# Joint gather table and a forward scan in the first phase of a four-layer graph network

## Chip, cores and metric

The kernel runs on one core of one Trainium2 chip. The metric is the device time of one execution in microseconds; a lower number is better. The core has TensorE (PE), VectorE (DVE), ScalarE (ACT), GpSimd (POOL) and SyncE (SP); DMAs are issued by SP, ACT and POOL and carried out by 16 DMA engines.

## What is computed

50,000 nodes with 128 features (x), 25,000 edges sorted by their target dst, with sources src. Four graph layers stand one behind another, each `x = x + layer(relu(layernorm(x)))`. The change touches the first:

```python
loop = arange(N); s = concat([src, loop]); t = concat([dst, loop])
deg = segment_sum(ones, t)
dinv = rsqrt(deg)
xw = h @ W                      # h = relu(layernorm(x))
msgs = xw[s] * (dinv[s] * dinv[t])[:, None]
agg = segment_sum(msgs, t) + b
x1 = x + where(agg >= 0, agg, prelu_a * agg)
```

The other three (a weighted sum, an attention with four heads, and an MLP on edges) follow in later phases.

## The kernel before

The edges are cut into 200 tiles of 125 (EPT); a tile has 126 rows (RW), row 0 being a carry of the tile before. Four tiles make a group (GT = 4), 50 groups in all (NGE). The dense part cuts the 50,000 x rows into 128-partition blocks of four rows each, two blocks per group. A target that ends in a tile has its row updated there; nodes with no edge are done by the dense part.

Phases run one after another, with all engines meeting between them:

- **phase_prep** (L266 to L493) loads the edges, marks where targets change, and scans for each edge's degree. ACT issues the index loads of two groups (L465), then takes one square root (L467), which DVE waits for (L429). PE turns the columns after DVE's reciprocal. SP stores the row tables "dr" (targets), "fm", "f5" (0 where a new target starts, 1 else) and "bm". POOL gathers x rows for groups 1 and 2 (L343).
- **phase_hist** (L503 to L666) counts the edges of each node with one-hot matmuls and gives a table R of 50,000 rows with two numbers each: where the node's row will lie, and its 1/sqrt(deg). POOL gathers the target rows of every fourth group ahead (L551) and the rows of groups 0 and 3 (L554, L555). At its end SP stores R (L566, L567) and waits for it (L568).
- **phase_first** (L669 to L1092) is a pipeline of 50 iterations. POOL (L791 to L805) gathers per group 4 times 126 entries of R (tile Rd), 4 times 126 rows of x for the sources (Xs), and, but for every fourth group, 4 times 126 for the targets (Xd), each one indirect DMA through gather_rows (L496 to L500). A gate ahead of the source rows waits for the messages of four groups before, one ahead of the target rows for DVE's update (L912) of four groups before. DVE takes statistics (L829, L835), scales (L856 to L864), builds the 0/1 selection matrices (L873; later phases read them again) and does the final adds (L889, L893, L912). ACT makes the messages M and the self terms Hd (L973). The sum over equal targets is `M^T S` on PE (L1059) for a tile, S being the selection matrix. What a tile hands on to the next is its carry: PE's product `S^T M` (L1057), whose first row ACT copies into row 0 of the next tile's M (L930); then the next tile's product may start. ACT copies the four sums out of PSUM (L1007), and PE multiplies by W (L1090) into psY, which it shares with the dense part. PE's part of this phase is fully unrolled; the others loop over four iterations at a time.
- The second, project, softmax, attend, x3 and mlp phases follow. The second phase already sums with a scan on DVE (L1245) over rows turned by PE, with the mask "f5".

The order of work on each engine is written out by hand in each engine's `body`. The queues of SP and ACT issue DMAs in program order.

Of the kernel before, what the change touches and what calls it, by code (L numbers as in the profile page):

```python
# [37 lines left out]
GT = 4  # L38
# [11 lines left out]
E4 = GT * EPT  # L50
EPS = 1e-5
# [124 lines left out]
class Keep:  # L176


    def __init__(self, m):
# [36 lines left out]
        self.s_first_idx = m.sem("first_idx")  # L216
        self.s_own = m.ring("own_gathered", NX)
# [48 lines left out]
def phase_prep(nc, m, kp, T, a):  # L266
# [111 lines left out]
    def _(dve):  # L378
# [69 lines left out]
        dve.tensor_tensor(kp.dinv2[:, :], kp.dinvc[:, :], kp.dinvc[:, :], ALU.mult)  # L448
# [47 lines left out]
def gather_rows(pool, dst, table, idx, s_rows):  # L496

    for q in range(GT):
        pool.indirect_dma_start(dst[:, q, :], None, table,  # L499
# [3 lines left out]
def phase_hist(nc, m, kp, T, a):  # L503
# [54 lines left out]
    def _(sp):  # L558
# [8 lines left out]
        sp.dma_start(T["R"][MAIN:N, :], RT[0:TAIL, NF, :]).then_inc(s_st, 16)  # L567
        sp.wait_ge(s_st, 32)  # L568
# [100 lines left out]
def phase_first(nc, m, kp, T, a):  # L669
# [18 lines left out]
    Rd = [sb(f"rd{i}", [RW, GT, 2]) for i in range(4)]  # L688
# [6 lines left out]
    AT = sb("at", [128, GT, RW])  # L695
# [6 lines left out]
    psC = m.ps("carry", [128, 512])  # L702
# [9 lines left out]
    e_idx, s_rows, e_dr = kp.s_first_idx, kp.s_gathered, m.ring("e_drow_loaded", 2)  # L712
    e_dd, e_sc, e_bi = sem("e_dd"), sem("e_scale"), sem("e_bias")
    e_s0, e_m, e_hd, e_ci, e_co, e_a, e_at, e_y, e_q, e_p, e_b, e_x1 = (sem("e_select"), sem("e_messages"), sem("e_self"),
        sem("e_carry_in"), sem("e_carry_out"), sem("e_summed"), sem("e_sum_out"), sem("e_product"), sem("e_parts"),
        sem("e_prelu"), sem("e_back"), sem("e_x1"))
    e_s1, s_own = m.ring("e_x1_stored", 2), sem("own_loaded")

    gathered, _ = kp.counts(3 * GT, 0)
# [19 lines left out]
    def complete(t, u):  # L739

        if u:
            return landed(t, u, 4, 3 * GT)
        return landed(t, 0, 4, 2 * GT) + 16 * GT

    @block.sync
    def _(sp):
        def load(t, u):
# [42 lines left out]
    def _(pool):  # L790
        def body(t, u):  # L791
# [18 lines left out]
    def _(dve):  # L810
# [10 lines left out]
        def stats(t, u):  # L821
# [11 lines left out]
            for w, x in enumerate((Xs[u], Xd[u])):  # L833
                for q in range(GT):
                    ins = dve.bn_stats(st[r][0:RW, 2 * XD + w * GT + q, :], x[:, q, :])  # L835
            ins.then_inc(s_st, 1)
            cols = bass.ds(t * GT, GT)
            dve.tensor_copy(kp.idx[:, cols], Rd[u][:, :, 0])
            dve.tensor_tensor(dd[r][:, :], Rd[u][:, :, 1], kp.dinvc[:, cols], ALU.mult).then_inc(e_dd, 1)
# [26 lines left out]
        def select(t, u):  # L866
# [7 lines left out]
            ins.then_inc(e_s0, 1)  # L874

# [19 lines left out]
        def body(t, u):  # L895
# [12 lines left out]
            if there(g2, NGE):  # L908
# [3 lines left out]
                dve.tensor_tensor(Xo[u2 % 2][:, :, :], Xd[u2][:, :, :], psE[0:RW, :].rearrange("p (q d) -> p q d", q=GT), ALU.add).then_inc(e_x1, 1)  # L912
            dense_x(g2, u2, 1)
# [6 lines left out]
    def _(act):  # L920
        def carry(g, r, q):
            if not there(g, NGE):
                return
            act.wait_ge(e_m, g * GT + q + 1)
            if before(g, 1) and q == 0:
                act.activation(M[r][0:1, q, :], kp.zrow[0:1, 0:128], ACT.Copy).then_inc(e_ci, 1)
                return
            act.wait_ge(e_co, g * GT + q)
# [1683 lines left out]
```

## Time and profile before

| | us |
|---|---|
| median of 3 runs | 3320.96 (3319.3 to 3325.31) |
| profiled execution, its time | 3321.88 |
| its span, first to last instruction | 3320.4 |
| mean granted TensorE clock | 0.822 of full |

The profile is of one execution. The page gives for each engine its busy time; the views show them by windows, by groups of instructions, and in order of time. Phases by their first instructions: preparing from 0, counting from 32.5, first from 189.7, second from 1162.5 us. Over the span PE is busy for 64%, DVE 63%, ACT 54%, POOL 44%. "POOLq", "SPq" and "ACTq" are the engines' queues that issue. In a row of a group the mean is that of one instruction; what stands behind the bar is the engine's idle time just ahead of the group, and what ended it.

### The profile page before, as it was taken

The numbers are of one execution on the slowest core, as the hardware profiler recorded it, in microseconds if no ns is written. First come the engines' busy times: TensorE is split into PE (matmuls) and PEld (weight loads), VectorE is DVE, ScalarE is ACT, GpSimd is POOL, SyncE is SP. The second block draws the span as 40 slices with busy tenths as digits, with TensorE's granted clock in tenths as the row PEclk, the third lists the DMA queues.
The fourth block names the chain that finished last, engine by engine and source line by source line (L and its number), as shares of the span: only waits on it lengthen the run. The fifth ranks groups of instructions, "written<-read, shape, count | busy, mean of one in ns | idle before, by whom it ended". The sixth has DMA issues, their size and how long they took to land. (4 is left out here: it accounts for less than half of the span.)

```text
span 3320.4 us, 50005 instructions
## 1 busy us (share of the span) xinstructions
PE 2126.1 (64%) x9815; PEld 1425.3 (43%) x9815; DVE 2091.0 (63%) x8546; ACT 1792.7 (54%) x4330; POOL 1453.4 (44%) x1445
## 2 busy tenths in 40 slices
PE   2345555555555546664676757966665688888886
PEld 0123333343334435553576654433333355554543
DVE  4565555566555656666566667868887466666663
ACT  1456665566556635565676643449997233333332
POOL 7345555555555365553545410000000555665553
PEclk7777777777777867788777779989999799999898
DMA  3134444444444456665444425439998433333331
GB/s 81 34 84 135 135 131 127 135 132 137 131 128 133 127 133 176 177 180 162 120 139 131 133 65 146 129 83 300 309 307 280 113 81 86 88 91 88 83 87 33
DMA packets 472869, 445.69 MB, mean 134 GB/s; under 512 B 58660, under 2 KB 369235, under 8 KB 472721
## 3 DMA queue, kind: packets, MB, share of 16 engines
q1 hardware_dynamic: 406288, 369.74, 38.4%
q0 software_dynamic: 64192, 74.09, 9.0%
q8 instruction: 77, 1.26, 0.2%
q14 instruction: 72, 0.58, 0.1%
q10 hardware_dynamic: 2240, 0.01, 0.0%
HBM read 262.86 MB, written 184.63 MB: 135 GB/s over the span
## 5 line engine op out<-in xcount | busy, mean ns | idle before, releaser
L2340 POOL DMA_INDIRECT out_dram<-mlp_ou,mlp_iro x200 | 212.7, 1063 | 247.5 <-issue 246.5
L1057 PE MATMUL first_ps_carry<-first_m,k_S 126*126 126x128 f32 x400 | 104.6, 350 | 331.7 <-issue 300.7
L499 POOL DMA_INDIRECT second_xs<-t_X,second_irs x200 | 206.3, 1032 | 181.4 <-issue 69.3
L499 POOL DMA_INDIRECT project_xs<-t_X,project_irs x200 | 200.7, 1003 | 175.4 <-ACT project_he L1545 99.9
L499 POOL DMA_INDIRECT a_xd<-in_x_dram,a_ird x152 | 164.7, 1084 | 250.4 <-DVE first_xo L912 213.2
L2322 POOL DMA_INDIRECT mlp_bx<-t_X,k_bslot x2 | 2.0, 1014 | 610.5 <-POOLq L2587 610.2
L1057 PEld LDWEIGHTS first_ps_carry<-first_m,k_S 126*126 126x126 f32 x400 | 77.9, 232 | 428.0 <-issue 427.8
L499 POOL DMA_INDIRECT first_rd<-t_R,a_irs x200 | 202.3, 1011 | 132.8 <-POOLq L2587 72.2
L499 POOL DMA_INDIRECT a_xs<-in_x_dram,a_irs x200 | 203.1, 1015 | 99.9 <-issue 58.4
L930 ACT ACTIVATE first_m<-first_ps_carry 1x128 f32<-1x128 f32 x199 | 50.7, 255 | 344.9 <-remote 310.6
L2333 POOL DMA_INDIRECT mlp_xs<-t_X,mlp_irs x200 | 205.6, 1028 | 63.4 <-issue 59.0
L2381 DVE TENSOR_TENSOR_SCAN mlp_ms<-mlp_fm,mlp_ms,mlp_mm 128x500 f32<-128x500 f32 x98 | 122.6, 1258 | 163.1 <-ACT mlp_mm L2457 129.5
L2504 PE MATMUL mlp_ps_e<-mlp_h,mlp_we 128*128 128x504 f32 x400 | 188.6, 617 | 20.3 <-issue 11.9
L2457 ACT ACTIVATE mlp_mm<-mlp_ps_m,mlp_bn 128x500 f32<-128x500 f32 x100 | 67.7, 677 | 228.2 <-remote 115.5
L2516 PE MATMUL mlp_ps_m<-mlp_e,mlp_wn 128*128 128x504 f32 x400 | 185.4, 586 | 0.0
L2207 PE MATMUL x_ps_o<-x_ht,x_wd 128*128 128x512 f32 (+1 forms) x198 | 116.9, 674 | 95.5 <-DVE x_ht L2107 79.7
L2531 PE MATMUL mlp_ps_y<-mlp_wn,mlp_ms 128*126 128x128 f32 x800 | 120.0, 313 | 78.1 <-issue 43.0
L2149 ACT ACTIVATE x_z<-x_x,x_nbm,l_mr 128x128 f32<-128x128 f32 x391 | 160.5, 488 | 14.5 <-DVE x_wd L2082 14.5
L2531 PEld LDWEIGHTS mlp_ps_y<-mlp_wn,mlp_ms 128*126 128x126 f32 x800 | 115.7, 226 | 107.7 <-issue 66.2
L959 ACT ACTIVATE first_h<-first_x,first_nb,first_rs 128x128 f32<-128x128 f32 x391 | 159.7, 481 | 1.8 <-DVE first_nb L862 1.8
L1580 PE MATMUL project_ps_gram<-project_h 128*128 128x129 f32 (+1 forms) x782 | 138.6, 326 | 28.4 <-issue 24.7
L1565 ACT ACTIVATE project_h<-project_x,project_nb,project_rm 128x128 f32<-128x128 f32 x391 | 155.3, 484 | 0.0
(399 smaller groups left out, 6637.7 us busy)
## 6 DMA issues: line engine op xcount, KB each, us to landing
t_X<-first_x SPq DMA_DIRECT2D x194, 256.0 KB, 2.1
first_x<-in_x_dram SPq DMA_DIRECT2D x97, 256.0 KB
project_x<-t_X SPq DMA_DIRECT2D x97, 256.0 KB
x_x<-t_X SPq DMA_DIRECT2D x97, 256.0 KB, 4.3
t_X<-x_x SPq DMA_DIRECT2D x97, 256.0 KB, 3.1
out_dram<-x_ou SPq DMA_DIRECT2D x97, 256.0 KB
t_G<-second_g SPq DMA_DIRECT2D x50, 267.8 KB
t_X<-first_xo SPq DMA_DIRECT2D x50, 252.0 KB
```

Source lines behind the costliest of these rows:

```text
L499: pool.indirect_dma_start(dst[:, q, :], None, table, bass.IndirectOffsetOnAxis(ap=idx[:, q:q + 1], axis=0)).then_inc(s_rows, 16)
L959: ins = act.activation(Hh[2 * r + h][0:p, q, :], X[2 * u + h][0:p, q, :], ACT.Relu, bias=nb[r][0:p, c:c + 1], scale=rs[r][0:p, c:c + 1])
L1057: pe.matmul(psC[0:RW, 128 * q:128 * (q + 1)], s0, M[r][:, q, :], start=True, stop=True).then_inc(e_co, 1)
L1565: ins = act.activation(Hm[w][0:p, q, 0:128], X[2 * k + h][0:p, q, :], ACT.Relu, bias=nb[k][0:p, c:c + 1], scale=rm[k][0:p, c:c + 1])
L1580: ins = pe.matmul(psN[:, 0:129], Hm[w][0:p, q, 0:128], Hm[w][0:p, q, :], start=first, stop=final)
L2149: ins = act.activation(Z[s % 2][0:p, q, :], X2[s][0:p, q, :], ACT.Relu, bias=nbm[0:p, c], scale=kp.mr2[0:p, c, 1])
L2333: pool.indirect_dma_start(Xs[u][:, q, :], None, T["X3"], bass.IndirectOffsetOnAxis(ap=irs[u][:, q:q + 1], axis=0)).then_inc(s_rows[u], 16)
L2340: pool.indirect_dma_start(out, bass.IndirectOffsetOnAxis(ap=iro[s][:, q:q + 1], axis=0), OU[s][:, q, :], None, bounds_check=N - 1, oob_is_ ...
L2381: dve.tensor_tensor_scan(Ms[r][:, h, 1:1 + E4], fm[f][:, :], Mb[r][:, h, :], init, ALU.mult, ALU.add).then_inc(s_ms, 1)
L2504: ins = pe.matmul(psE[h][:, 0:W4], we[:, w, h * 128:(h + 1) * 128], Hb[r][:, w, :], start=(w == 0), stop=(w == 1))
L2516: ins = pe.matmul(psM[h][:, 0:W4], wn1[:, w, h * 128:(h + 1) * 128], x, start=(w == 0), stop=(w == 2))
L2531: ins = pe.matmul(psY[r2][0:RW, q * 128:(q + 1) * 128], Ms[r2][:, w, q * EPT:q * EPT + RW], wn2[:, w, :], start=(w == 0), stop=(w == 1))
```

## The change

1. A table XR of 50,000 rows with 130 numbers each joins x and R. In phase_prep, between its index loads and its square root, ACT issues eight DMAs that copy x into its first 128 columns; at the end of phase_hist SP writes R's two columns into it, after its store of R. In phase_first the source gather takes 130 numbers from XR and the gather from R falls away, but for groups 0 to 3, whose x rows were gathered earlier: these still take two numbers from R. Before group 4 POOL waits for both parts of XR.
2. The sum over equal targets becomes a scan: PE turns M and Hd with the identity, adding both into psA; DVE scans psA along the edges with the mask f5, whose rows SP loads per group (fr), and starts each group with the last column of the one before. The self terms' factor dinv2 is multiplied by lastc, the mask of a target's last edge, so that only that column counts them. The carry products, ACT's carry copies and its copy out of PSUM fall away; ACT does all four tiles' messages at the start of its body. The product with W goes to a PSUM bank of its own (psQ).

The diff, cut to its core:

```diff
+XR = D + 2
+PIECES = 8
-        self.Xs = [m.sb(f"xs{i}", [RW, GT, 128]) for i in range(4)]
+        self.Xs = [m.sb(f"xs{i}", [RW, GT, XR]) for i in range(4)]
...
-        dve.tensor_tensor(kp.dinv2[:, :], kp.dinvc[:, :], kp.dinvc[:, :], ALU.mult)
+        done(dve.tensor_tensor(kp.dinv2[:, :], kp.dinvc[:, :], kp.dinvc[:, :], ALU.mult))
+        dve.tensor_tensor(kp.dinv2[:, :], kp.dinv2[:, :], kp.lastc[:, :], ALU.mult)
...
+        for i in range(PIECES):
+            o = slice(i * (N // PIECES), (i + 1) * (N // PIECES))
+            act.dma_start(T["XR"][o, 0:D], a["x"][o, :]).then_inc(kp.s_copied, 16)
         act.wait_ge(s_f, 11)
         act.activation(v[:, 1, :, :], v[:, 2, :, :], ACT.Sqrt).then_inc(s_act, 1)
...
-def gather_rows(pool, dst, table, idx, s_rows):
+def gather_rows(pool, dst, table, idx, s_rows, lo=0, hi=D):
...
         sp.dma_start(T["R"][MAIN:N, :], RT[0:TAIL, NF, :]).then_inc(s_st, 16)
+        sp.dma_start(T["XR"][0:MAIN, 128:XR].rearrange("(p r) c -> p r c", p=128), RT[:, 0:NF, :]).then_inc(kp.s_joined, 16)
+        sp.dma_start(T["XR"][MAIN:N, 128:XR], RT[0:TAIL, NF, :]).then_inc(kp.s_joined, 16)
         sp.wait_ge(s_st, 32)
...
+            if there(t, NGE):
+                r = u % 2
+                if not before(t, 2):
+                    gate(kp, sp, e_at, t - 1)
+                sp.dma_start(fr[r][:, :].rearrange("p (k j) -> p k j", k=GT),
+                             T["f5"][bass.ds(t * GT, GT), :].partition_broadcast(128)).then_inc(e_fr[r], 16)
...
-            gather_rows(pool, Rd[u], T["R"], irs[u], s_rows[u])
-            if not before(t, 4):
-                gate(kp, pool, e_m, (t - 3) * GT)
-            if not before(t, 4):
-                gather_rows(pool, Xs[u], a["x"], irs[u], s_rows[u])
-            if u and not before(t, 4):
+            if before(t, 4):
+                gather_rows(pool, Xs[u], T["R"], irs[u], s_rows[u], D, XR)
+                if t == 3:
+                    gate(kp, pool, kp.s_copied, 16 * PIECES)
+                    gate(kp, pool, kp.s_joined, 32)
+                return
+            gate(kp, pool, e_m, (t - 3) * GT)
+            gather_rows(pool, Xs[u], T["XR"], irs[u], s_rows[u], 0, XR)
+            if u:
                 gate(kp, pool, e_x1, t - 3)
-            if u and not before(t, 4):
                 gather_rows(pool, Xd[u], a["x"], ird[u], s_rows[u])
...
+        def summed(g, r):
+            if there(g, NGE):
+                dve.wait_ge(e_fr[r], landed(g, r, 2))
+                dve.wait_ge(e_a, g + 1)
+                if not before(g, 2):
+                    dve.wait_ge(e_y, g - 1)
+                if not before(g, 1):
+                    dve.wait_ge(e_at, g)
+                init = 0.0 if before(g, 1) else AT[1 - r][:, W4 - 1:W4]
+                dve.tensor_tensor_scan(AT[r][:, :], fr[r][:, :], psA[:, 0:W4], init, ALU.mult, ALU.add).then_inc(e_at, 1)
...
+            summed(t - 1, (u - 1) % 2)
             dense_x(g2, u2, 1)
...
-            edge_rows(g1, s1, 0)
-            carry(g1, r1, 0)
+            for q in range(GT):
+                edge_rows(g1, s1, q)
...
-            if there(g1, NGE):
-                act.wait_ge(e_a, g1 + 1)
-                if not before(g1, 1):
-                    act.wait_ge(e_y, g1)
-                act.activation(AT[:, :, :], psA[:, 0:W4].rearrange("p (q e) -> p q e", q=GT), ACT.Copy).then_inc(e_at, 1)
...
-        def sums(t, r, q):
+        def turned(t, r):
...
+            for q in range(GT):
+                pe.wait_ge(e_hd, t * GT + q + 1)
+                ag = psA[:, q * RW:(q + 1) * RW]
+                pe.matmul(ag, M[r][:, q, :], kp.ident[0:RW, 0:RW], start=True, stop=False)
+                ins = pe.matmul(ag, Hd[r][:, q, :], kp.ident[0:RW, 0:RW], start=False, stop=True)
+            ins.then_inc(e_a, 1)
...
+                pe.matmul(psQ[:, 0:W4], kp.w0[:, :], AT[r1][:, :], start=True, stop=True).then_inc(e_y, 1)
```

## Rows read from the trace of the kernel before

**Rows 1.** Busy time of each engine in each phase (window, length, engines, clock, DMA share, GB/s).
```profile
core 0: us, PE busy (x) PEld busy (x) DVE busy (x) ACT busy (x) POOL busy (x), PEclk, DMA share, GB/s
0.00:32.50 32.50, 4.64 (x27) 3.64 (x27) 17.57 (x62) 1.70 (x2) 19.80 (x42) 1.00 0.45 72
32.50:189.70 157.20, 50.75 (x204) 17.70 (x204) 82.39 (x381) 61.39 (x101) 66.40 (x70) 0.70 0.18 49
189.70:1162.50 972.80, 535.77 (x2480) 378.79 (x2480) 573.35 (x2623) 594.65 (x1488) 537.34 (x520) 0.76 0.44 130
1162.50:1540.00 377.50, 231.65 (x1251) 180.26 (x1252) 257.31 (x1233) 215.22 (x536) 206.32 (x200) 0.78 0.64 169
```

**Rows 2.** Groups of instructions of the first phase, POOL (busy, mean ns, idle before).
```profile
L499 POOL DMA_INDIRECT first_rd<-t_R,a_irs x200 | 202.3, 1011 | 132.8 <-POOLq L2587 72.2 <-issue 60.6
L499 POOL DMA_INDIRECT a_xs<-in_x_dram,a_irs x184 | 186.8, 1015 | 94.6 <-issue 53.8 <-ACT first_m L973 40.8
L499 POOL DMA_INDIRECT a_xd<-in_x_dram,a_ird x136 | 148.3, 1090 | 245.6 <-DVE first_xo L912 213.2 <-issue 32.4
```

**Rows 3.** The same view for ACT.
```profile
L930 ACT ACTIVATE first_m<-first_ps_carry 1x128 f32<-1x128 f32 x199 | 50.7, 255 | 344.9 <-remote 310.6 <-issue 33.2 <-PE first_ps_carry L1057 1.0
...
L1007 ACT ACTIVATE first_at<-first_ps_agg 128x504 f32<-128x504 f32 x50 | 28.8, 576 | 1.3 <-PE first_ps_agg L1060 1.0 <-remote 0.2
```

**Rows 4.** Timeline of DVE: the first instruction of three iterations (start, us).
```profile
638.04 0.26 DVE L814 COPY a_irs<-k_srci 126x4 int32 x1
...
649.82 0.16 DVE L814 COPY a_irs<-k_srci 126x4 int32 x1
...
716.58 0.21 DVE L814 COPY a_irs<-k_srci 126x4 int32 x1
```

**Rows 5.** Timeline of POOL, first and last of 12 gathers, then of ACT.
```profile
646.73 1.40 POOL L499 DMA_INDIRECT a_xd<-in_x_dram,a_ird  x1 [7.11 <-DVE first_xo L912]
...
661.91 1.00 POOL L499 DMA_INDIRECT a_xs<-in_x_dram,a_irs  x1 [0.30 <-issue]
...
662.94 0.27 ACT L930 ACTIVATE first_m<-first_ps_carry 1x128 f32<-1x128 f32 x1 [7.10 <-remote]
```

**Rows 6.** Busy time in short stretches with and without gathers on POOL.
```profile
66.00:76.00 10.00, 1.49 (x4) 0.43 (x4) 1.16 (x7) 1.01 (x2) 7.56 (x9) 0.50 0.38 101
136.00:146.00 10.00, 6.34 (x31) 2.20 (x29) 10.00 (x53) 9.17 (x16) 0.00 (x0) 1.00 0.00 0
638.00:650.00 12.00, 9.15 (x51) 6.14 (x52) 11.29 (x56) 12.00 (x32) 3.98 (x5) 0.98 0.71 224
700.00:706.00 6.00, 0.05 (x1) 0.00 (x0) 0.00 (x0) 0.00 (x0) 4.48 (x6) 0.50 0.16 33
1262.50:1273.30 10.80, 7.63 (x48) 5.59 (x46) 5.84 (x28) 6.99 (x18) 8.62 (x8) 0.94 0.78 216
```

**Rows 7.** Groups of DVE's instructions in the second phase: its scan.
```profile
L1245 DVE TENSOR_TENSOR_SCAN second_at<-second_fr,second_at,second_ps_agg 128x504 f32<-128x504 f32 x49 | 60.4, 1233 | 0.1
```

**Rows 8.** Timeline of the preparing phase, ACT's queue and ACT.
```profile
6.30 1.75 ACTq L465 DMA_DIRECT2D a_ird<-in_dst_dram  x4
...
21.22 0.41 ACT L467 ACTIVATE prep_v<-prep_v 100x250 f32<-100x250 f32 x1 [11.86 <-DVE prep_v L426]
```

**Rows 9.** Timeline of SP's queue: loads of 504 pieces of 512 B each.
```profile
1994.97 0.33 SPq L1803 DMA_DIRECT2D attend_ge<-t_GE  x1
...
1999.39 1.00 SPq L1806 DMA_DIRECT2D attend_gd<-t_G  x1
```

**Rows 10.** Windows in which the 16 DMA engines are nearly full.
```profile
1997.00:2005.00 8.00, 3.90 (x11) 2.92 (x12) 4.37 (x12) 0.85 (x3) 0.00 (x0) 0.53 1.02 272
...
2250.00:2500.00 250.00, 163.66 (x731) 88.93 (x732) 203.99 (x330) 232.50 (x550) 0.00 (x0) 0.97 0.95 307
```

**Rows 11.** Timeline of SP's queue at the end of the counting phase.
```profile
185.36 0.43 SPq L567 DMA_DIRECT2D t_R<-hist_RT  x1
...
189.75 0.84 SPq L754 DMA_DIRECT2D first_x<-in_x_dram  x2
```

More of the change, by code:

```diff
@@ L687, in phase_first @@
     Xo = [sb(f"xo{i}", [RW, GT, 128]) for i in range(2)]
-    Rd = [sb(f"rd{i}", [RW, GT, 2]) for i in range(4)]
+    fr = [sb(f"fr{i}", [128, W4]) for i in range(2)]
     dr = [sb(f"dr{i}", [RW, W4]) for i in range(2)]
@@ L694, in phase_first @@
     Hd = [sb(f"hd{i}", [RW, GT, 128]) for i in range(2)]
-    AT = sb("at", [128, GT, RW])
+    AT = [sb(f"at{i}", [128, W4]) for i in range(2)]
     Re = sb("re", [128, GT, RW])
@@ L701, in phase_first @@
     psB = m.ps("b", [128, 512])
-    psC = m.ps("carry", [128, 512])
+    psQ = m.ps("edge_product", [128, 512])
     psA = m.ps("agg", [128, 512])
@@ L711, in phase_first @@
         sem("back"), sem("x1"), sem("x2"))
-    e_idx, s_rows, e_dr = kp.s_first_idx, kp.s_gathered, m.ring("e_drow_loaded", 2)
+    e_idx, s_rows, e_fr = kp.s_first_idx, kp.s_gathered, m.ring("e_mask_loaded", 2)
+    e_dr, e_s0 = m.ring("e_drow_loaded", 2), sem("e_select")
     e_dd, e_sc, e_bi = sem("e_dd"), sem("e_scale"), sem("e_bias")
-    e_s0, e_m, e_hd, e_ci, e_co, e_a, e_at, e_y, e_q, e_p, e_b, e_x1 = (sem("e_select"), sem("e_messages"), sem("e_self"),
-        sem("e_carry_in"), sem("e_carry_out"), sem("e_summed"), sem("e_sum_out"), sem("e_product"), sem("e_parts"),
-        sem("e_prelu"), sem("e_back"), sem("e_x1"))
+    e_m, e_hd, e_a, e_at, e_y, e_q, e_p, e_b, e_x1 = (sem("e_messages"), sem("e_self"), sem("e_turned"), sem("e_summed"),
+        sem("e_product"), sem("e_parts"), sem("e_prelu"), sem("e_back"), sem("e_x1"))
     e_s1, s_own = m.ring("e_x1_stored", 2), sem("own_loaded")
-    gathered, _ = kp.counts(3 * GT, 0)
+    gathered, _ = kp.counts(2 * GT, 0)
+    for s in range(4):
+        kp.gathered[s] += 16 * GT
     kp.gathered[0] -= 16 * GT * NX
@@ L741, in complete @@
         if u:
[L742 to L743 removed]
+            return landed(t, u, 4, 2 * GT) + 16 * GT
+        return landed(t, 0, 4, GT) + 32 * GT
     @block.sync
@@ L920, in _ @@
     def _(act):
[L921 to L928, printed above, removed]
-            o = 128 * ((q + GT - 1) % GT)
-            act.activation(M[r][0:1, q, :], psC[0:1, o:o + 128], ACT.Copy).then_inc(e_ci, 1)
         def ht(t, h):
@@ L972, in edge_rows @@
                 c = w * GT + q
-                act.activation(dst[:, q, :], x[:, q, :], ACT.Relu, bias=bi[r][:, c:c + 1],
+                act.activation(dst[:, q, :], x[:, q, 0:D], ACT.Relu, bias=bi[r][:, c:c + 1],
                                scale=sc[r][:, c:c + 1]).then_inc((e_m, e_hd)[w], 1)
@@ L988, in body @@
             ht(g1, 0)
-            edge_rows(g1, s1, 1)
-            carry(g1, r1, 1)
             ht(g1, 1)
-            edge_rows(g1, s1, 2)
-            carry(g1, r1, 2)
             if there(t, NGE):
@@ L1031, in product @@
                     pe.wait_ge(s_q, g - 1)
-                if h == 1 and not before(t, 1):
-                    pe.wait_ge(e_q, t)
                 pe.matmul(featps((psZ, psY)[h], g), kp.w0[:, :], feat(HTr[h], g), start=True, stop=True).then_inc(s_z, 1)
@@ L1045, in back @@
                 ins.then_inc(s_b, 1)
-        def sums(t, r, q):
+        def turned(t, r):
             if not there(t, NGE):
                 return
-            if q == 0:
-                pe.wait_ge(e_s0, t + 1)
-                if not before(t, 1):
-                    pe.wait_ge(e_at, t)
-            pe.wait_ge(e_hd, t * GT + q + 1)
-            gate(kp, pe, e_ci, t * GT + q + 1)
-            s0 = kp.select(t, q)
-            pe.matmul(psC[0:RW, 128 * q:128 * (q + 1)], s0, M[r][:, q, :], start=True, stop=True).then_inc(e_co, 1)
-            ag = psA[:, q * RW:(q + 1) * RW]
-            pe.matmul(ag, M[r][:, q, :], s0, start=True, stop=False)
-            ins = pe.matmul(ag, Hd[r][:, q, :], kp.ident[0:RW, 0:RW], start=False, stop=True)
-            if q == GT - 1:
-                ins.then_inc(e_a, 1)
+            if not before(t, 1):
+                pe.wait_ge(e_at, t)
+            for q in range(GT):
[4 more added lines that the diff above has]
+            ins.then_inc(e_a, 1)
         def body(t, u):
@@ L1068, in body @@
             turn(g1, r1, 1)
-            sums(g1, r1, 0)
+            turned(g1, r1)
             back(g2, 0)
             product(g1, 0)
-            sums(g1, r1, 1)
             if there(g2, NGE):
@@ L1087, in body @@
                     pe.wait_ge(e_q, g1)
-                if there(2 * g1 + 1, XG):
-                    pe.wait_ge(s_q, 2 * g1 + 2)
-                pe.matmul(psY[:, 0:W4].rearrange("p (q e) -> p q e", q=GT), kp.w0[:, :], AT[:, :, :], start=True, stop=True).then_inc(e_y, 1)
+                pe.matmul(psQ[:, 0:W4], kp.w0[:, :], AT[r1][:, :], start=True, stop=True).then_inc(e_y, 1)
         straight(NGE, 3, body)
```

18 lines of the change are left out of this document (8 added, 10 removed).

## The prediction

> **What bounds the kernel now.** I read the busy times by phase first [rows 1]. The part that the change touches is the first phase, 972.8 us for 50 groups of four edge tiles, 19.5 us a group, and no engine is busy for more than 594.65 us of it. So something makes all engines wait together. The groups of instructions say what POOL does there: 520 indirect DMAs, 200 for the table entries, 184 for x rows of the sources, 136 for those of the targets [rows 2]. ACT is idle for 344.9 us ahead of its 199 carry copies, nearly all of it put down to "remote" [rows 3], that is, to a semaphore update with no finished instruction beside it.
>
> The timelines show the pattern. One iteration takes 11.78 us (649.82 − 638.04), but four take 78.54 (716.58 − 638.04) [rows 4]. In the quick one ACT is busy without a gap and DVE for 11.29 of 12 us; at 700 to 706 us nothing works but POOL, which issues its gathers one behind another [rows 6]. A run of 12 gathers goes from 646.73 to 662.91, and ACT, idle for 7.10 us, starts again at 662.94, as the run ends [rows 5]. The counting phase shows the same without table or carry: beside POOL's gathers DVE is busy for 1.16 us of 10, after them for all 10 [rows 6]. So I read: a long unbroken run of indirect DMAs on POOL stops the core from about 8 us into the run until its end. An 8-gather run in the second phase (10.8 us) leaves the others at work: PE 7.63, ACT 6.99, DVE 5.84 us [rows 6].
>
> A rule speaks against this reading: by the Trainium skill, "SBUF — State Buffer", section "SBUF: two separate sides", only DVE shares ports with GpSimd, and PE and ACT never wait on anyone. The trace has PE and ACT idle too [rows 6], so it is no port of that kind; by the rule alone fewer gathers would give back nothing of the stops on PE and ACT.
>
> **The change, part by part.**
> *Gathers.* Per four groups POOL issues 44 DMAs (4 × 4 entries, 4 × 4 source rows, 3 × 4 target rows). The change leaves 28. A gather of 512 B rows and one of 8 B entries take the same 1.01 us [rows 2], so a 520 B row is taken as 1.01 too, plus the 0.30 between two [rows 5]. What matters is the runs. Now the gate on DVE's target update is followed by 12 gathers, once by 16, once by 4. After it the order is target rows, source rows of the next group, gate: runs of 8, 8 and, where the group that has its targets preloaded comes by, 12 (the gate on messages opens some 9 us after the run's start, before its first 10.4 us are over). Stops now: 78.5 − 4 × 11.8 = 31.4 us per four groups. After: the 12-run costs its 8 us; an 8-run 10.4 − 8 = 2.4 by the first phase's onset and 0 by the second phase's row, I take 1.2. Together 10.4. Gain 12.5 × (31.4 − 10.4) = 263 us.
> *The scan.* DVE gets one of 128x504 from PSUM per group: 1.23 us [rows 7]. DVE's 573.35 us / 50 = 11.5 become 12.7; with its small gaps an iteration is 12.8 instead of 11.8: +50 us. DVE is then the bound: the selects stay, since later phases read them.
> *Carries.* ACT loses four carry copies and the copy out of PSUM: (50.7 + 28.8) / 50 = 1.6 us of 11.9 [rows 1, 3]; PE loses the four carry products. Both lie beside DVE's 12.8 us and give nothing more. If DVE were not the bound, ACT's 10.3 would be. ACT now makes all messages ahead of the parts that DVE's PReLU step needs, some 2.6 us more before them; its slack of 2.5 us covers that, and without it DVE would wait there.
> *Mask load.* SP issues one more DMA of 258 KB per group, under 0.5 us of issue on a queue that mostly waits. 972.8 us × 130 GB/s / 50 is 2.5 MB a group [rows 1]; 2.8 MB in 15.3 us is 183 GB/s, under the 272 to 307 of the fullest stretches [rows 10]. Nothing.
> So the first phase loses 263 − 50 = 213 us (972.8 to 760). Bounds: if each gather costs alike, the stops shrink as 28/44, gain 143 − 50 = 93; if no stop is left, 393 − 50 = 343.
> *The joined columns.* At the end of the counting phase SP writes 8 B into each of 50,000 rows, 390 pieces in each of 128 partitions, behind the store at 185.36. Nothing in the trace has that many pieces. The first phase's loads are issued on the same queue [rows 11], and the phase begins only when SP is through. Free of other work, a DMA of 504 pieces is issued in 0.33 us, with the engines full in 1.00 [rows 9]: 50,000 / 504 is 99 of them, 33 to 99 us. The slow end moves 512 B a piece, the quick end has room, and 8 B are nearer to that: +33 us, all on the path, since POOL's first gathers wait for the phase too. The source gathers' wait for these columns is then over.
> *The copy of x.* ACT issues eight DMAs of 6250 rows of 512 B, memory to memory, after its index loads (over at 8.05) and ahead of the square root at 21.22, which the inverse degrees, the turned columns and so the whole counting phase wait for [rows 8]. Does ACT get past them? On SP's queue an issue of 504 pieces grows from 0.33 to 1.00 us; the row at 1999.39 is the eighth from 1994.97 on [rows 9]. Eight are 4032 pieces, and at 272 GB/s [rows 10], 531 pieces a microsecond, about half can have gone. So some 2,000 can be under way, and the issuing engine is held until a DMA's pieces fit. Of 50,000 pieces 48,000 must be gone before ACT is free. How long the copy takes, from both sides: 25.6 MB at 272 GB/s, as in the stretch of 512 B pieces, is 94 us; counted as 51.2 MB of reads and writes at 307 GB/s, the most a long stretch shows, it is 167 [rows 10]. I take 150, nearer to the row with both directions, a little under it since there the engines were full (share 0.95) and not shown to be held by the memory. ACT is free at 8 + 0.96 × 150 = 152, so preparing takes 131 us longer (77 and 147 at the ends). POOL's early gathers lie in there; the index arithmetic ahead of the root is done long before. Once ACT is held, POOL's gate on the copy (in the first phase) costs nothing, it ended long ago.
> The Trainium skill ("DMA: Bandwidth & Descriptors", "Why a DMA increments its semaphore by 16 and not by 1") has a DMA use the largest number up to 16 that divides its slowest dimension: 6250 rows would run on 10 engines, an estimate of 150 us at the page's split and the 30 ns a piece that the first bound holds. No row here shows the split; the sum would be the same by it.
> *Small edits* on DVE in preparing (one product of 126x200, one wait): under 1 us.
>
> **Sum.** Against the profiled execution, 3321.88 us: + 131 + 33 − 213 = 3273; the median of the runs is 0.9 lower: 3272 us. Time from no change can be told at about 0.2%, 6.6 us.
>
> **The rivals.**
> *ACT is not held.* The queue takes eight commands and the copy runs behind preparing and counting, where the DMA share is 0.45 and 0.18 [rows 1]. For it: even 504 pieces were issued in 0.33 us. Against: the 1.00 us ones [rows 9]. 3322 + 33 − 213 = 3142. The same page, "Issuing engines are not separate DMA queues", says an issue is usually small beside its DMA, and so points to this case.
> *The copy is slower than any row bounds* (slower than before). A piece read from and written to memory may cost more than one that has the SBUF on one side, and writes at a 520 B pitch more than even ones. Its place is ACT's stream ahead of the root. It decides from where preparing grows by 180 us, 0.96 T − 13 = 180, T = 201 us. At 250 us: 3322 + 227 + 33 − 213 = 3369.
> *The stops follow the number of gathers, not the length of runs.* For it: the second phase, with 4 gathers a group, keeps no engine busy for more than 257 of its 377.5 us [rows 1]. The gain is 93: 3322 + 131 + 33 − 93 = 3393, slower too.
> **How the numbers follow.** Held, with a copy under 201 us and shorter stops: 0.52, own range 3200 to 3335 (77 to 147 us of copy, stops varied by 40 us). Not held: 0.18. Slower copy: 0.17. Stops by number: 0.13. Faster: the first less a small tail at its upper end, and the second, 0.68; same 0.03; slower 0.29. The range takes in the not-held case at its lower end and most of the slow ones: 3125 to 3390.
>
> **What would show it.** The profile should have ACT's queue busy in preparing for over 100 us and the root near 150; the counting phase as long as before plus 33 us of SP's queue; in the first phase runs of at most 12 gathers, DVE busy at some 80% and an iteration of 12.8 us between stops, the phase near 760. Wrong: a root at 21 us (then near 3142), a root after 195, an 8-run that stops the core for its whole length, or columns that take over 100 us.

## The result, and the profile after

The changed kernel takes 3371.99 us in the median of 9 runs (3360.51 to 3390.05), beside 3320.78 for the kernel before (10 runs): a ratio of 1.0151, 95% interval 1.0125 to 1.0178. It is slower by 1.5%, where I had forecast 3272 and given faster 0.68. The time lies in the range; the sign is wrong. The profiled execution took 3378.73 us, 106 more than the sum made for it.

The windows by phase. The first ends with ACT's first instruction of the counting phase, which came at 36.8 us before (some 4 us behind the cut in [rows 1]); the counting phase is cut in two, before and after the store of R:

```profile
0.00:184.40 184.40, 4.64 (x27) 3.63 (x27) 22.00 (x78) 1.70 (x2) 23.53 (x50) 1.00 0.70 145
184.40:332.40 148.00, 51.32 (x204) 17.82 (x204) 78.92 (x367) 61.31 (x101) 62.48 (x63) 0.71 0.22 57
332.40:408.50 76.10, 0.00 (x0) 0.00 (x0) 0.00 (x0) 0.00 (x0) 0.00 (x0) 0.50 1.86 10
408.50:1225.30 816.80, 493.09 (x2080) 302.18 (x2080) 617.14 (x2677) 542.93 (x1238) 345.10 (x336) 0.81 0.58 172
1225.30:1603.30 378.00, 233.86 (x1245) 179.73 (x1246) 255.26 (x1220) 214.97 (x535) 204.51 (x200) 0.79 0.63 169
```

Preparing is 148 us longer (184.4 in place of 36.8). The counting phase has 76 us at its end in which no engine computes, 72 more than the 4 us between the last store and the first load of before [rows 11]; the counting itself is 1 us shorter, which leaves 71. The first phase is 816.8 us in place of 972.8, so 156 less, where 213 was forecast; the second is as long as before. 148 + 71 − 156 − 6 (all later phases) is the 57 us between the two spans.

The timelines of ACT and of SP show the two delays in front of the first phase:

```profile
8.10 160.58 ACTq L473 DMA_DIRECT2D t_XR<-in_x_dram  x8
...
170.00 0.41 ACT L475 ACTIVATE prep_v<-prep_v 100x250 f32<-100x250 f32 x1
184.45 0.62 ACT L653 ACTIVATE hist_sq<-hist_ir,hist_nrk 126x391 f32<-126x391 f16 x1 [14.03 <-DVE hist_pk L604]
```

```profile
332.43 0.63 SPq L576 DMA_DIRECT2D t_XR<-hist_RT  x1
333.11 74.94 SPq L577 DMA_DIRECT2D t_XR<-hist_RT  x1
408.56 0.83 SPq L766 DMA_DIRECT2D first_x<-in_x_dram  x2
```

ACT is held by the copy; its root comes at 170.00 instead of 21.22 [rows 8]. The second fence holds a surprise. A piece is one contiguous stretch that a DMA moves, here 8 B. The command with 49,920 pieces is taken in 0.63 us; what is held is the next one, with only 80 pieces. The copy shows the same (its row stands with e11: of the eight commands the first took 0.87 us). This suggests that a command isn't held until its own pieces fit: the queue takes it whole and then holds the engine at the following one. e1 tests this.

In the first phase POOL's runs are 8, 12 and 8 gathers in four groups, as forecast. The run of 12 and the two gaps beside it, from POOL's timeline:

```profile
889.71 1.00 POOL L507 DMA_INDIRECT a_xd<-in_x_dram,a_ird  x1 [4.96 <-DVE first_xo L943]
...
904.40 0.99 POOL L507 DMA_INDIRECT a_xs<-t_XR,a_irs  x1 [0.30 <-issue]
923.17 1.00 POOL L507 DMA_INDIRECT a_xd<-in_x_dram,a_ird  x1 [17.78 <-DVE first_xo L943]
```

And DVE's copy of the indices, once per iteration, the counterpart of [rows 4]:

```profile
865.38 0.17 DVE L834 COPY a_irs<-k_srci 126x4 int32 x1 [3.98 <-issue]
877.96 0.26 DVE L834 COPY a_irs<-k_srci 126x4 int32 x1
893.40 0.27 DVE L834 COPY a_irs<-k_srci 126x4 int32 x1
914.43 0.17 DVE L834 COPY a_irs<-k_srci 126x4 int32 x1
931.55 0.17 DVE L834 COPY a_irs<-k_srci 126x4 int32 x1 [4.25 <-issue]
```

A pass of four groups takes 931.55 − 865.38 = 66.2 us; before it took 78.5, and 61.6 were forecast (4 × 12.8 + 10.4). New is the idle time at the first instruction behind the loop's branch: about 4.2 us put down to "issue", 33.1 us over eight passes, and none in the kernel before. The page's line of the DMA queue q14, instruction fetches, has grown from 72 packets to 121.

### The profile page after: what moved, and what is told of

Same layout as the page of the kernel before. It is cut to its first block and busy times, and to the rows that moved or that the text cites. A ratio compares the mean times of both kernels' runs of the same rounds, so it can differ in the third digit from the quotient of the medians.

```text
span 3377.2 us, 48481 instructions
## 1 busy us (share of the span) xinstructions
PE 2083.6 (62%) x9415; PEld 1351.3 (40%) x9415; DVE 2135.0 (63%) x8597; ACT 1742.7 (52%) x4080; POOL 1262.8 (37%) x1261
## 5 line engine op out<-in xcount | busy, mean ns | idle before, releaser
L507 POOL DMA_INDIRECT second_xs<-t_X,second_irs x200 | 204.5, 1023 | 180.5 <-ACT second_m L1251 78.5
L507 POOL DMA_INDIRECT a_xs<-t_XR,a_irs x184 | 183.3, 996 | 68.6 <-issue 57.3
L2502 PE MATMUL mlp_ps_e<-mlp_h,mlp_we 128*128 128x504 f32 x400 | 181.0, 596 | 13.4 <-issue 7.4
L1052 PE MATMUL first_ps_b<-k_ident,first_rp 128*128 128x128 f32 x391 | 73.6, 320 | 153.2 <-DVE first_x L920 153.2
L1014 ACT ACTIVATE first_sd<-first_mv,k_eps 128x16 f32<-128x16 f32 x50 | 15.4, 308 | 283.3 <-DVE first_mv L868 210.1
L1033 PE MATMUL first_ps_t<-k_ident,first_h 128*128 128x128 f32 x391 | 71.8, 321 | 130.8 <-ACT first_h L980 116.3
L1578 PEld LDWEIGHTS project_ps_gram<-project_h 128*128 128x128 f32 (+1 forms) x782 | 127.1, 239 | 51.4 <-issue 44.3
```

Of the source, the lines that this page charges most:

```text
L507: pool.indirect_dma_start(dst[:, q, lo:hi], None, table, bass.IndirectOffsetOnAxis(ap=idx[:, q:q + 1], axis=0)).then_inc(s_rows, 16)
L1578: ins = pe.matmul(psN[:, 0:129], Hm[w][0:p, q, 0:128], Hm[w][0:p, q, :], start=first, stop=final)
L2502: ins = pe.matmul(psE[h][:, 0:W4], we[:, w, h * 128:(h + 1) * 128], Hb[r][:, w, :], start=(w == 0), stop=(w == 1))
```

## The experiments

Each ratio is to runs of the kernel before on the same chip; the changed kernel stands at 1.0151. The chips differ: the kernel before takes 3334.93 us beside e1 to e4, 3324.26 beside e5 to e8, and 3281.01 beside e9 to e11. So runs on different chips are compared by their ratios, and their times in us only roughly. The length of the first phase is taken from SP's first load to the second phase's first statistics on DVE: 1011.7 us before, 854.7 after. A pass is four iterations by DVE's index copy. Two lengths vary between runs whose commands for them are the same. In the changed kernel, e3, e4, e5, e9 and e12 the root comes at 162 to 175 us. In these, e1 and e11 SP's second command of the columns, the tail's 80 pieces, is held for 62 to 81. No run here shows why. A difference of some 30 us or less between two of these kernels is therefore read from the first phase and not from the whole time.

**e1, the copy in one command.**

```diff
-PIECES = 8
+PIECES = 1
```

> The changed kernel with the copy of x issued as one DMA of 50,000 rows in place of eight of 6,250. Theory A (a queue takes one command whole, whatever its number of pieces, and holds the engine only at the next command; the trace of after has 49,920 pieces taken in 0.63 us and the first copy in 0.87, the second in 32.92): ACT is free at 9 us, the root is back near 21 us from 170, 147 us less: 3225, up to 3260 where the copy slows the loads and gathers beside it. Theory B (the engine is held until all but about 2,000 pieces have gone, as my prediction had it): root still near 170 us and 3372.

Measured: 0.9761 (0.9706 to 0.9817), 3249.77 us. ACT's timeline:

```profile
8.12 0.58 ACTq L473 DMA_DIRECT2D t_XR<-in_x_dram  x1
...
21.25 0.41 ACT L475 ACTIVATE prep_v<-prep_v 100x250 f32<-100x250 f32 x1 [11.24 <-issue]
59.83 0.62 ACT L653 ACTIVATE hist_sq<-hist_ir,hist_nrk 126x391 f32<-126x391 f16 x1 [38.16 <-DVE hist_pk L604]
```

50,000 pieces are issued in 0.58 us, and the root is back at 21.25. Theory A holds, and B, the prediction's reason for the stall, falls. Of the 148 us 125 come back. The counting phase still begins 23 us later than before the change (59.83 against 36.8): SP's stores of the row tables are slow beside the copy. One store before the change, and the same in e1:

```profile
14.80 0.34 SPq L373 DMA_DIRECT2D t_f<-prep_f  x1
...
19.90 4.75 SPq L377 DMA_DIRECT2D t_f<-prep_f  x1
```

**e2, the columns from ACT's queue.**

```diff
-        sp.dma_start(T["XR"][0:MAIN, 128:XR].rearrange("(p r) c -> p r c", p=128), RT[:, 0:NF, :]).then_inc(kp.s_joined, 16)
-        sp.dma_start(T["XR"][MAIN:N, 128:XR], RT[0:TAIL, NF, :]).then_inc(kp.s_joined, 16)
...
+        act.wait_ge(s_st, 32)
+        act.dma_start(T["XR"][:, 128:XR].rearrange("(p r) c -> p r c", p=16), T["R"].rearrange("(p r) c -> p r c", p=16)).then_inc(kp.s_joined, 16)
```

> The changed kernel with the joined columns written by one DMA from ACT's queue, out of the stored table R in memory, once R is stored; SP has no column DMA. Theory A (the first phase waited only because SP's tail command stood behind the 49,920 pieces): SP's first loads come some 72 us sooner, POOL's source gathers of the fifth group still wait for the columns, so 10 to 25 us come back: 3310 to 3325. Theory B (the 8 B pieces fill the DMA engines, and whatever loads stand beside them are as late): under 20 us gained, 3350 to 3372.

Measured: 1.0086 (1.0050 to 1.0123), 3359.23 us. That is 22 us below the changed kernel by the ratios and 13 by the times, and it lies in theory B's range. Theory A's range (3310 to 3325) doesn't fit its own "10 to 25 us come back" from 3372, and the time lies outside it. SP's first loads come at 330.80 us, 5 behind the store of R, as A had it. But POOL's gate on the fifth group's source rows opens only at 435.32 (the view doesn't name the semaphore), and DVE waits. POOL's timeline, then DVE's:

```profile
435.32 1.00 POOL L507 DMA_INDIRECT a_xs<-t_XR,a_irs  x1 [83.23 <-issue]
```

```profile
399.42 0.87 DVE L849 BATCH_NORM_STATS2 first_st<-first_x 128x6 f32<-128x128 f32 x4 [7.89 <-DMA first_x<-in_x_dram]
...
441.90 0.88 DVE L855 BATCH_NORM_STATS2 first_st<-a_xs 126x6 f32<-126x128 f32 x4 [36.83 <-DMA a_xs<-t_XR,a_irs]
```

Moving the command off SP's queue only moves the wait from SP to the gathers. The pieces, now out of memory and beside the loads, take from 330 to 435 us; four groups of work are less than that, and the loads beside them are late too. e8 gives the columns eight groups.

**e3, e4, e12: the gap at DVE's branch.** e3 makes the selections in one instruction a group:

```diff
-            for q in range(GT):
-                k = bass.ds(t * GT + q, 1)
-                ins = dve.tensor_scalar(kp.select(t, q), dr[r][:, q * RW:(q + 1) * RW], kp.dcol[:, k], None, ALU.is_equal)
-            ins.then_inc(e_s0, 1)
...
+            dve.tensor_tensor(o, dr[r][:, :].rearrange("p (q e) -> p q e", q=GT),
+                              kp.dcol[:, bass.ds(t * GT, GT)].unsqueeze(2).to_broadcast([RW, GT, RW]), ALU.is_equal).then_inc(e_s0, 1)
```

> The changed kernel with the four selection compares of a group made by one instruction of 126x504, the same result. DVE's loop pass of four groups shrinks from 304 recorded instructions to about 280 (before the change it was 293), its work by some 0.2 us a group. Theory A (DVE's loop has outgrown the store of instructions: 4.2 us idle at the loop's branch in 8 passes, with instruction fetches on the DMA queues only since the change): the gap is gone, 35 to 50 us less, 3325 to 3337. Theory B (the gap is a stop by POOL's run): gap stays, at most 10 us less, 3360.

Measured: 1.0068 (1.0033 to 1.0103), 3351.09 us. A pass has 280 recorded instructions, and the gap is gone:

```profile
886.24 0.17 DVE L834 COPY a_irs<-k_srci 126x4 int32 x1
898.66 0.31 DVE L834 COPY a_irs<-k_srci 126x4 int32 x1
914.30 0.30 DVE L834 COPY a_irs<-k_srci 126x4 int32 x1
```

The iterations are 21.1, 12.4, 15.6 and 15.4 us, a pass 64.5. The phase is 839.0 us, 15.7 less, not the 35 to 50 that I had expected; the two ratios differ by 28 us, but in this profile the root comes 8 us sooner and the tail command is held for 11 us less, by commands that e3 doesn't change. With the gap, an iteration of 17.1 us is followed by one of 12.6, 29.7 together; without it the two take 28.0. So more than half of the 4.2 us gap had lain on a stop that POOL's run causes anyway.

e4 adds waits that are long satisfied to e3:

```diff
+            for _ in range(8):
+                dve.wait_ge(s_set, 2)
             indices(t + 3, (u + 3) % 4)
```

> As e3, plus eight waits a group on DVE that are long satisfied, so that a pass has about 312 instructions again, with under 2 us more work per pass. Theory A (length of the loop): the 4.2 us gap at the branch and the instruction fetches are back, 30 to 60 us slower than e3. Theory B (not the length): the time of e3 plus at most 15 us.

Measured: 1.0105 (1.0072 to 1.0137), 3373.62 us. A pass has 297 to 298 recorded instructions, and the gap is back:

```profile
914.38 0.22 DVE L834 COPY a_irs<-k_srci 126x4 int32 x1 [3.15 <-issue]
```

The phase is 855.2 us, 16 longer than e3's, and the whole is 12 us above e3 by the ratios, whose intervals overlap. The gap came as theory A has it, but at no more than half its price of 30 to 60 us: the whole time alone would fit theory B's "at most 15". More instructions also move the end of the loop, so these two don't tell its length from its place. e12 leaves the loop as it is and moves it:

```diff
+        for _ in range(112):
+            dve.sem_inc(kp.s_gate, 1)
         dve.wait_ge(s_act, 1)
```

> The changed kernel with 112 increments of an unused counter on DVE ahead of its wait for the square root, where DVE stands idle for some 150 us anyway. DVE's loop in the first phase keeps its length of 304 recorded instructions and begins 112 instructions further on in the program. Theory A (it is the length of the loop that brings the 4.2 us gap at its branch; passes of 291 to 293 have none, of 297 to 304 have it): the gap and the fetches stay, time of the changed kernel, 3372. Theory B (it is the place of the loop against fixed blocks of instructions: by the counts of the traces a pass that begins at the 649th instruction and ends at the 941st has no gap, one that ends at the 970th has it; 112 further on it lies in the next blocks with room): no gap, no fetches, some 15 us less, as e3's phase against e4's: 3357.

Measured: 1.0045 (1.0010 to 1.0080), 3293.85 us beside 3279.46 for before. One pass:

```profile
839.59 0.26 DVE L836 COPY a_irs<-k_srci 126x4 int32 x1
...
888.23 0.26 DVE L836 COPY a_irs<-k_srci 126x4 int32 x1
903.61 0.26 DVE L836 COPY a_irs<-k_srci 126x4 int32 x1
```

There is no gap, with all 304 instructions in the pass: it is the place, theory B. The pass is 64.0 us, the phase 830.5. The changed kernel's phase was 854.7, but that is another chip; e11, with the same loop in its old place on e12's chip, has the gap and 844.9. So the place is worth 14 us in the phase, as e3 and e4 had it (16). The time fell by more, 35 us by the ratio; its root came at 162 us and its tail command took 62, the quick ends of what these vary by. The pages' lines on instruction fetches say the same, before (72 packets), after (121, and so in e4) and e12 (82):

```profile
q14 instruction: 72, 0.58, 0.1%
```

```profile
q14 instruction: 121, 0.99, 0.1%
```

```profile
q14 instruction: 82, 0.67, 0.1%
```

The Trainium skill, "Advanced Engine Details and Errata", section "ISA Cache", has each engine but TensorE keep two blocks of 256 instructions. By that rule a loop of 304 stays if it touches two blocks, and parts of it are fetched anew in every pass if it touches three. e12 agrees with this and not with a rule of length: in the traces q14 has packets in every pass of the changed kernel's loop, and none in e12's from 567 to 1080 us. Counted in the records, the loop begins at about the 649th instruction before the change and at the 666th after it; whether just these two lie on either side of a block's edge no run here shows, since instructions ahead of the first recorded one aren't counted.

**e5, the joint table without the scan.** Copy, columns and gathers as in the changed kernel; carries, their copies and products as before.

> The joint table alone: copy, joined columns and 520 B gathers as in the changed kernel, but messages summed as before with the four carries on ACT and PE, no scan. Theory A (the scan only costs: it makes DVE the bound and lengthens its loop): an iteration of 11.8 us, stops as in the changed kernel (e3's iterations of 15.4, 21.0, 12.4, 15.7 us are 14.9 over four quick ones), so 62 us for four groups in place of 66.2: 50 us under the changed kernel, 3320, about the time of before. Theory B (the scan is what lets the shorter runs pay, carries would wait for each other in the stops): 3372 or more.

Measured: 0.9835 (0.9766 to 0.9904), 3278.22 us: faster than before, and 3.1% below the changed kernel. The phase is 774.3 us, 80 below the changed kernel's 854.7, where I had expected 50. The timelines of POOL and DVE tell why:

```profile
841.36 1.00 POOL L506 DMA_INDIRECT a_xs<-t_XR,a_irs  x1 [4.21 <-ACT first_m L985]
...
853.93 1.39 POOL L506 DMA_INDIRECT a_xd<-in_x_dram,a_ird  x1 [7.44 <-DVE first_xo L924]
```

```profile
813.62 0.26 DVE L826 COPY a_irs<-k_srci 126x4 int32 x1
...
845.08 0.16 DVE L826 COPY a_irs<-k_srci 126x4 int32 x1
857.00 0.16 DVE L826 COPY a_irs<-k_srci 126x4 int32 x1
872.02 0.26 DVE L826 COPY a_irs<-k_srci 126x4 int32 x1
```

Here ACT makes the messages later in its body. POOL's gate on them is still shut when its run of 8 ends, and the 12 gathers fall into 8 and 4 with 4.2 us between. The pass is 58.4 us: one iteration of 11.9 and three of 15.0 to 15.9. Of the 7.8 us to the changed kernel's 66.2, the scan's work on DVE is 2.4 (4 × 0.6, by the quick iterations 12.4 and 11.8), the branch 1.7 (66.2 − 64.5, e3), and 3.7 are left, which I put down to the longer run; no run here takes it by itself.

**e6, the scan without the joint table.** No copy, no columns, the gathers of before.

> The scan alone: messages summed by the scan, tables and gathers as before (44 indirect DMAs for four groups), no copy of x and no joined columns. Theory A: four iterations of 12.4 us plus the stops of before, 31.4, plus 1.7 for DVE's longer loop: 82.7 us against 78.5, 30 to 53 us slower than before: 3350 to 3374. Theory B (the scan lies in what the stops leave idle): within 10 us of before.

Measured: 1.0134 (1.0070 to 1.0198), 3373.34 us, at the upper end of theory A. The phase is 1071.8 us, 60 longer than before. The pass is 85.0 us and has the gap:

```profile
852.25 0.17 DVE L822 COPY a_irs<-k_srci 126x4 int32 x1 [4.18 <-issue]
```

**e7, the kernel before with broken runs.**

```diff
             gather_rows(pool, Rd[u], T["R"], irs[u], s_rows[u])
+            rest(4 * t)
...
             gather_rows(pool, Xs[u], a["x"], irs[u], s_rows[u])
+            rest(4 * t + 2)
```

`rest` clears a scratch tile twice, each time after a wait for the clear before.

> The kernel before with POOL's runs of gathers broken: after each group's four table gathers and after its four source gathers POOL clears a scratch tile of 128x512 twice, nothing else differs. Theory A (it is the unbroken run that stops the core, from 8 us on): no run is longer than 8 gathers, stops of 31.4 us per four groups become 3 to 10, less what POOL loses by the pauses: 3080 to 3180. Theory B (stops follow the number of gathers): the same 31.4 or more, 3320 to 3400.

Measured: 0.9637 (0.9599 to 0.9675), 3206.94 us. With the same 44 gathers per pass the phase loses 118 us, so the stops don't follow the number of gathers. The time lies above theory A's 3080 to 3180, for POOL has become the bound. The window of two passes:

```profile
597.70:737.50 139.80, 88.53 (x401) 63.52 (x402) 90.18 (x425) 96.50 (x242) 109.10 (x122) 0.81 0.49 149
```

44 gathers at 1.3 us and eight pauses that add some 1.3 us each are 68 of the 69.9 us of a pass. So fewer gathers do matter, once the runs are short.

**e8, what prepares the joint table put behind other work.** e5's kernel; ACT issues the copy as one command (in 16 parts) after the root, the columns come from ACT as in e2, groups 4 to 7 also gather from R, and the selections are those of e3.

```diff
-            if before(t, 4):
+            if before(t, 8):
                 gather_rows(pool, Xs[u], T["R"], irs[u], s_rows[u], D, XR)
+                if t >= 4:
+                    gather_rows(pool, Xs[u], a["x"], irs[u], s_rows[u])
```

> The joint table with carries, its preparation moved out of the way: the copy of x is one DMA over 16 parts, issued by ACT after the square root; the columns are one DMA by ACT from the stored R; the first eight groups (four before) gather their entries from R, so the columns have eight groups of time; the selection compares are one instruction a group. By theory A of e1, e2 and e5: first phase 62 x 12.5 = 776 us plus 20 for the four extra groups' gathers against 972.8, preparing and counting 0 to 25 longer, a wait for the columns of 0 to 30: 3321 - 177 + 30 = 3175, range 3130 to 3230. Theory B (the copy and the 8 B pieces slow the counting and first phases by their own length wherever they lie): 3321 - 177 + 150 + 60 = 3354.

Measured: 0.9370 (0.9333 to 0.9407), 3118.07 us: 6.3% below the kernel before, and below theory A's 3130 to 3230. Four things changed at once against e5, and no run takes them singly. POOL still waits for the columns once, ahead of the eighth group's target rows:

```profile
320.06 1.00 POOL L505 DMA_INDIRECT a_xd<-in_x_dram,a_ird  x1 [21.76 <-DMA t_XR<-t_R]
```

**e9, the changed kernel with broken runs.** Pauses as in e7, shorter (two clears of 128x256, some 0.9 us), ahead of each group's source and target gathers.

> The changed kernel with POOL clearing a scratch tile of 128x256 twice ahead of each group's source gathers and again ahead of its target gathers, so that no run in the first phase is longer than four gathers. Theory A (what is left of the stops hangs on runs of 8 and 12, and with them gone the iteration is DVE's 12.4 us): four groups in 50 to 54 us in place of 66.2, 150 to 200 us less: 3170 to 3220. Theory B (8-gather runs cost nothing and the longer iterations are waits for data that the pauses only add to): 3360 to 3400.

Measured: 0.9801 (0.9730 to 0.9871), 3210.34 us, 3.4% below the changed kernel by the ratios. The three copies about the branch:

```profile
885.59 0.27 DVE L846 COPY a_irs<-k_srci 126x4 int32 x1
902.95 0.37 DVE L846 COPY a_irs<-k_srci 126x4 int32 x1 [4.49 <-issue]
915.55 0.26 DVE L846 COPY a_irs<-k_srci 126x4 int32 x1
```

Three iterations are quick, 12.4 to 12.6 us; so the iterations of 15.4 and 15.6 beside runs of eight had held stops too. With no stop to cover it the gap at the branch shows in full: 17.4 us, 5 over the others. The pass is 54.8 us, just above theory A's 50 to 54, and the phase 720.0; e11, on the same chip without pauses, has 65.9 and 844.9.

**e10, e8 with the pauses, in the counting phase too.**

```diff
         for j in range(NX):
             gather_rows(pool, D[j], a["x"], kp.dsti[:, 4 * (j + 1) * GT:(4 * (j + 1) + 1) * GT], s_dg[j])
+            rest()
```

> The kernel of e8 (joint table with carries, copy and columns behind other work) with the pauses of e9 in the first phase and also after every four gathers in the counting phase, whose 64 gathers are one run of 83 us. Theory A: the first phase goes at 48 to 52 us per four groups in place of 58 (75 to 125 us less), and the counting phase no longer stands still beside its gathers (148 us to 95 or 110): 3118 - 100 - 45 = 2973, range 2940 to 3020. Theory B (in the counting phase it is the DVE work that ends last, gathers or not): 3020.

Measured: 0.9262 (0.9199 to 0.9325), 3036.12 us, the fastest of these kernels. Its windows: the counting phase, the time up to the first phase, the first phase's start, the rest of it; and ACT's queue.

```profile
45.50:154.30 108.80, 59.99 (x204) 19.51 (x204) 85.72 (x367) 61.84 (x101) 74.62 (x95) 0.71 1.16 191
...
154.00:222.00 68.00, 0.00 (x0) 0.00 (x0) 0.31 (x1) 0.00 (x0) 0.05 (x1) 0.50 1.11 139
222.00:347.00 125.00, 65.17 (x297) 46.51 (x297) 70.45 (x346) 75.54 (x191) 67.79 (x86) 0.74 1.18 116
347.00:941.00 594.00, 423.04 (x2205) 304.49 (x2206) 483.93 (x2184) 520.85 (x1315) 398.25 (x494) 0.87 0.65 197
```

```profile
23.57 0.60 ACTq L474 DMA_DIRECT2D t_XR<-in_x_dram  x1
172.88 48.40 ACTq L672 DMA_DIRECT2D t_XR<-t_R  x1
```

The counting phase takes 108.8 us beside the same gathers and the same copy with which e8's takes 147.6 (42.9 to 190.5 us): what held it was POOL's run of 64 gathers. The time misses the expected 2973, and by more than it seems: the forecast started from e8's 3118, on a chip where the kernel before is 43 us slower. By the ratios e10 is 1.2% below e8. What it gains in the two phases it loses in part between them, because the copy is now the last to end: ACT, which issues the columns behind it, is held until 221, and the first phase begins 67 us after the store of R, in place of 15 in e8.

**e11, the copy over 16 engines.** The commands have 6,240 rows, the last 6,320.

```diff
-            o = slice(i * (N // PIECES), (i + 1) * (N // PIECES))
-            act.dma_start(T["XR"][o, 0:D], a["x"][o, :]).then_inc(kp.s_copied, 16)
+            o = slice(i * (MAIN // PIECES), (i + 1) * (MAIN // PIECES) + (TAIL if i == PIECES - 1 else 0))
+            act.dma_start(T["XR"][o, 0:D].rearrange("(p r) c -> p r c", p=16), a["x"][o, :].rearrange("(p r) c -> p r c", p=16)).then_inc(kp.s_copied, 16)
```

> The changed kernel with each of the eight copies laid out as 16 parts of rows (6,240 or 6,320 rows) in place of 6,250 rows in a line. Theory A (6,250 rows use 10 of the 16 DMA engines, which carry the copy at 25 us a piece): a piece takes 10/16 of 21 us, 13 us, ACT is free at 8 + 7 x 13 = 100 us in place of 161 to 169, 60 to 70 us less: 3305. Theory B (the memory sets the rate of the copy, not the number of engines): unchanged, 3372.

Measured: 1.0165 (1.0093 to 1.0237), 3337.40 us: the changed kernel's ratio, theory B. The rows of the eight commands (shortest, median, longest in ns) and the pages' rows of their DMA queue, after and in e11:

```profile
L473 ACTq DMA_DIRECT2D t_XR<-in_x_dram x8: 870/21196/32922, 8.1 to 147.5; - x8
```

```profile
L473 ACTq DMA_DIRECT2D t_XR<-in_x_dram x8: 586/22520/30751, 8.1 to 150.2; - x8
```

```profile
q10 hardware_dynamic: 52320, 25.61, 3.7%
```

```profile
q10 hardware_dynamic: 52368, 25.61, 6.0%
```

The same pieces keep the engines busy 1.6 times as long, and the copy is no faster. Theory A's split agrees with the shares (3.7 / 6.0 is nearly 10 / 16); its consequence was wrong. 6,250 rows of 512 B, read and written in 21.2 us, are 302 GB/s on 10 engines; 6,240 in 22.5 us are 284 on 16.

## Why the prediction was wrong

Three terms of the sum failed, all the same way: the first phase gained 156 us and not 213, the joined columns cost 71 and not 33, and the copy 148 and not 131. That the time still lies in the range is luck: the prediction's own case was to end at 3335, and the range reached further only for its slower rivals, none of which came true. Its steps against the profiled executions:

| step | forecast, us | measured, us | off |
|---|---|---|---|
| preparing, the copy | +131 | +148 | +17 |
| the joined columns | +33 | +71 | +38 |
| first phase | −213 | −156 | +57 |
| later phases | 0 | −6 | −6 |
| sum | −49 | +57 | +106 |

*The copy.* ACT is held for most of it, as said, but not because "the issuing engine is held until a DMA's pieces fit": the queue takes a command of 50,000 pieces in 0.58 us, and the next waits for it (e1). So this step of the mechanism failed, and that the term came so near is luck twice over. With eight commands the two readings come out close. And two errors work against each other: T was taken as 150, chosen between 94 and 167. At 21.2 us a command, and with ACT held for 160.6 until the last is taken, it is some 182, above both ends: +31. But ACT is free after 0.88 of it and not 0.96: −14. The upper end, reads and writes at 307 GB/s, was the nearer row; "a little under it" was the wrong way. The 10 engines that the rule of the Trainium skill gave ("DMA: Bandwidth & Descriptors", "Why a DMA increments its semaphore by 16 and not by 1") agree with q10's shares, and as the prediction had it the sum doesn't depend on them (e11).

*The joined columns.* Of 33 to 99 us the quick end was taken, "8 B are nearer to that". The tail's command behind them was held for 62 to 81 us in the runs that issue them so, 1.2 to 1.6 ns a piece; 512 B pieces with the engines full take 1.9 (531 a microsecond, [rows 10]). So a piece 64 times smaller is little cheaper, the slow end was the nearer one, and the 71 us are over twice the term.

*The first phase.* The mechanism holds: e7, e9 and e10 show that what stops the core goes when the unbroken run is broken, with as many gathers as before. Its sizes are off by 4.6 us a pass, 57 in 12.5. An iteration beside 8 gathers is 3.0 to 3.2 us over a quick one, not 1.2: +3.8 for the two. The row of the second phase, from which the lower end came, has engines that wait for other work in any case. The one beside 12 gathers is 8.7 over, not 8. The quick iteration is 12.4 and not 12.8: −1.6. And 1.7 for the gap at DVE's branch were in no step: "DVE gets one of 128x504 from PSUM per group" counted the instruction's time and not where it puts DVE's loop.

*What the steps hid.* By e5 the joint table gains 237 us in the phase and the scan gives 80 of them back (60 beside the old gathers, e6), where the sum had 50. Besides the branch it is the runs: "ACT now makes all messages ahead ... its slack of 2.5 us covers that" asked who waits for ACT's later work, not which gate of POOL the early messages open. The prediction counted 8, 8 and 12 rightly, but took them as given; the runs of 8 and 4 that the carries leave were to be had.

*The rivals.* "ACT is not held" is what one command in place of eight gives, with the columns' 70 us still in it (e1, 3250). "The copy is slower than any row bounds" was half so: 182 us is above the 167 of the rows and below the 201 from which it was to decide. "The stops follow the number of gathers" fell with e7. None held what decided: three terms, each too good.

## What to carry to other kernels

Before a DMA of many pieces goes on a queue, look at the next command of that queue: one of 50,000 pieces costs its engine 0.6 us, and what stands behind it on the queue waits for nearly all of them. Where all engines stand still together, look at how long POOL issues indirect DMAs without a break; pauses that left runs of at most eight gained 3.6% on the kernel before (e7), and pauses after every four 3.4% on the changed one (e9). Take the parts of a change one at a time: here the table pays (1.7% faster, e5, with its preparation) and the scan doesn't (1.3% slower, e6), and moving the preparation behind other work, with e3's selections, gave 4.7% more (e8 beside e5).

## What the runs showed of the hardware

- ACT's queue takes a command of 50,000 pieces in 0.58 us (e1); SP's holds the engine for 74.94 us at one of 80 pieces behind 49,920 (after).
- PE, ACT and DVE stand still with the length of POOL's unbroken run of indirect DMAs, at the same number of them: passes of 65.9 and 54.8 us with 28 gathers (e11, e9, on one chip). What in POOL's run does this no run here shows.
- A loop of 304 instructions on DVE has an idle time of 4.2 us at its branch or none, by where it stands in the program (after and e11, e12).
- Memory to memory, rows of 512 B go at 302 GB/s of reads and writes together in commands of 6,250 rows and at 284 in 16 parts (after, e11), though the engines are busy 1.6 times as long in the second. 8 B pieces out of the SBUF take 1.2 to 1.6 ns each, all engines together (e12, e11).
